# Order of assembly, scores and first tokens in the attention stage of a fused block

### Which function is being tuned?

```python
# xf = layernorm over channels of x: 4 images x 512 channels x 256 positions
e1 = relu(einsum('dc,ncp->ndp', w1, xf) + b1[None, :, None])
e2 = relu(einsum('dc,ncp->ndp', w2, xf) + b2[None, :, None])
assembly = relu(einsum('oc,ncp->nop', w3, xf) + b3[None, :, None])
scores = einsum('ndi,ndj->nij', e1, e2)
attn = softmax(scores, axis=-1)
out = einsum('ncj,nij->nci', xf, attn)
y = alpha[0] * out + assembly          # x = x + y
# then: t = layernorm over channels of x, per token; t = t + experts(layernorm(t))
# experts: rmsnorm * ln_weight, router, top 4 of 16 experts, and a shared expert
```

### What was edited?

The scores alternate between banks ps and pg, and run two tiles ahead; the assembly of tile s+1 comes ahead of the turn and mix of tile s, and the first assembly comes ahead of the first score. The turned tokens alternate between ps and pg too. On DVE, assembly s+1 is added ahead of attention s, and the assembly of tile 5 and the last two row maxima ahead of the first tokens; the total of the absolute values (`abs_sum`) is taken after the first tokens instead of before them. On ACT, `exp(7)` moves up and `make_ternary` of chunks 0 and 1 moves behind the first four tokens. The products are the same ones.

```diff
         def zn_bank(t):
-            return pg if t < GROUP else (pg, pt, ps, pg)[t - GROUP]
+            return (ps, pg)[t % 2] if t < GROUP else (ps, pt, pg, ps)[t - GROUP]
+        def score_ps(s):
+            return (ps, pg)[s % 2][:, 0:SP]
...
             exp(5)
             relu(3)
+            sum_abs(10)
             turned_copy(4)
...
             exp(6)
             turned_copy(5)
+            exp(7)
             hi(0, 2, 0)
-            make_ternary(0)
-
-            exp(7)
             zn_copy(0)
             x_high(0)
-            turned_copy(6)
-            make_ternary(1)
             zn_copy(1)
             x_high(1)
+            turned_copy(6)
...
             x_high(3)
+            make_ternary(0)
+            make_ternary(1)
             make_ternary(2)
...
             def score(s):
                 n, i = divmod(s, 2)
                 pe.wait_ge(e_ready, 2 * n + 2)
-                if s >= 1:
-                    pe.wait_ge(prob_ready, s)
-                T.matmul(ps[:, 0:SP], e12[:, n % 2, 0, i * P:(i + 1) * P], e12[:, n % 2, 1, :],
+                if s >= 2:
+                    pe.wait_ge(prob_ready, s - 1)
+                T.matmul(score_ps(s), e12[:, n % 2, 0, i * P:(i + 1) * P], e12[:, n % 2, 1, :],
                          start=True, stop=True).then_inc(scored, 1)
             def assemble(s):
+                pe.wait_ge(xn_cm_ready, s + 1)
...
             def turn_zn(t):
                 pe.wait_ge(zn_ready, t + 1)
-                if 1 <= t <= GROUP:
-                    pe.wait_ge(zn_cm_ready, t)
-                    pe.wait_ge(x_lo_ready, t)
+                if t < 2:
+                    pe.wait_ge(prob_ready, NT - 1 + t)
+                elif t <= GROUP:
+                    pe.wait_ge(zn_cm_ready, t - 1)
+                    pe.wait_ge(x_lo_ready, t - 1)
                 elif t == GROUP + 1:
                     pe.wait_ge(prob_t_ready, NT)
                 elif t == GROUP + 2:
-                    pe.wait_ge(prob_ready, NT)
+                    pe.wait_ge(zn_cm_ready, GROUP)
+                    pe.wait_ge(x_lo_ready, GROUP)
...
             reduce(0)
+            assemble(0)
             score(0)
+            score(1)
             for s in range(NT):
                 if s + 1 < NT:
-                    score(s + 1)
-                assemble(s)
+                    assemble(s + 1)
                 if s % 2 == 0 and s + 2 < NT:
                     reduce(s // 2 + 1)
+                if s == 6:
+                    turn_zn(0)
+                    turn_zn(1)
                 if s == 7:
-                    route(0)
-                if s >= 6:
-                    turn_zn(2 * (s - 6))
+                    turn_zn(2)
                 turn_prob(s)
                 if s == 0:
                     for t in REST:
                         turn_xn(t)
                 else:
                     mix(s - 1)
+                if s == 6:
+                    route(0)
                 if s == 7:
+                    turn_zn(3)
                     route(1)
-                if s >= 6:
-                    turn_zn(2 * (s - 6) + 1)
+                if s + 2 < NT:
+                    score(s + 2)
             mix(NT - 1)
...
+            add_assembly(0)
             row_max(0)
             row_max(1)
-            add_assembly(0)
-            row_max(2)
-            add_assembly(1)
+            add_assembly(1)
+            row_max(2)
             add_attention(0)
...
-            add_assembly(4)
             add_attention(3)
+            add_assembly(5)
+            row_max(6)
+            token_scales(FIRST)
+            row_max(7)
+            make_tokens(FIRST)
+            add_attention(4)
             dve.wait_ge(abs_ready, 3 * ABS_PARTS)
             V.tensor_reduce(abs_sum[:, :], abs_part[:, :, :], AX.X, ALU.add).then_inc(abs_added, 1)
-            token_scales(FIRST)
-            row_max(6)
+            add_assembly(6)
             dve.wait_ge(abs_summed, 1)
             link(V.tensor_scalar(inv_ws[:, :], abs_all[:, :], 1.0 / (C * W1), QEPS, ALU.mult, ALU.max))
             V.reciprocal(w_scale[:, :], inv_ws[:, :]).then_inc(scale_ready, 1)
-            make_tokens(FIRST)
-            add_assembly(5)
-            add_attention(4)
-            row_max(7)
             lo(0, 1, 0)
             x_low(0)
-            add_assembly(6)
+            x_low(1)
             add_attention(5)
-            x_low(1)
-            x_low(2)
             add_assembly(7)
             add_attention(6)
+            x_low(2)
             x_low(3)
             add_attention(7)
```

More of the change, by code:

```diff
@@ L535, in exp @@
                     act.wait_ge(prob_turned, s - 1)
-                S.activation(prob[:, s % 2, :], ps[:, 0:SP], ACT.Exp,
+                S.activation(prob[:, s % 2, :], score_ps(s), ACT.Exp,
                              bias=nmax[:, s:s + 1], accum_out=psum_row[:, s:s + 1]).then_inc(prob_ready, 1)
@@ L663, in _ @@
             sum_abs(9)
-            sum_abs(10)
             exp(5)
             relu(3)
+            sum_abs(10)
             turned_copy(4)
@@ L1053, in row_max @@
                 dve.wait_ge(scored, s + 1)
-                V.tensor_reduce(nmax[:, s:s + 1], ps[:, 0:SP], AX.X, ALU.max,
+                V.tensor_reduce(nmax[:, s:s + 1], score_ps(s), AX.X, ALU.max,
                                 negate=True).then_inc(max_ready, 1)
@@ L1249, in _ @@
             step(V.tensor_copy(place16[:, :], places[:, :]))
+            add_assembly(0)
             row_max(0)
             row_max(1)
-            add_assembly(0)
+            add_assembly(1)
             row_max(2)
-            add_assembly(1)
             add_attention(0)
+            add_assembly(2)
             row_max(3)
-            add_assembly(2)
             add_attention(1)
+            add_assembly(3)
             row_max(4)
             lo(0, 0, 0)
-            add_assembly(3)
             add_attention(2)
+            add_assembly(4)
             row_max(5)
```

### Where does the old version spend its time?

How to read it: one execution, slowest core, us unless ns; L and a number is a source line. 1 busy time by engine, 2 the same in 40 slices (tenths; PEclk the granted TensorE clock), 3 DMA queues, 4 the chain that set the end, 5 groups by cost and what they waited for, 6 DMA issues and landing times. The chain is left out here.

```text
span 987.7 us, 20741 instructions
## 1 busy us (share of the span) xinstructions
PE 943.7 (96%) x7700; PEld 614.6 (62%) x7701; DVE 635.7 (64%) x1299; ACT 543.2 (55%) x857; POOL 149.1 (15%) x174
## 2 busy tenths in 40 slices
PE   5998999799999999999999999999999999998997
PEld 4545544567866766866667866766784447774453
DVE  5288787457655545555547755754774986668776
ACT  3585786356654554655556754755673403233776
POOL 0000101102220201210201220220123741002000
PEclk9999999999999999999999999999999999999999
DMA  8780645666876566776567876776788730000001
GB/s 282 246 284 1 245 169 160 216 222 216 279 258 208 194 210 206 240 252 220 197 223 246 264 251 216 224 249 221 237 267 251 215 101 3 4 3 1 1 22 65
DMA packets 165567, 181.95 MB, mean 184 GB/s; under 512 B 54769, under 2 KB 133105, under 8 KB 165522
## 3 DMA queue, kind: packets, MB, share of 16 engines
q1 hardware_dynamic: 152882, 147.35, 45.9%
q0 software_dynamic: 9936, 32.12, 9.8%
q10 hardware_dynamic: 2704, 1.87, 0.6%
HBM read 155.09 MB, written 14.68 MB: 172 GB/s over the span
## 5 line engine op out<-in xcount | busy, mean ns | idle before, releaser
L1104 DVE SCALAR_TENSOR_TENSOR w_lo<-raw_first,w_hi 128x1024 f16<-128x1024 f32 x144 | 172.6, 1219 | 55.0 <-ACT w_hi L591 55.0
L858 PE MATMUL pa<-x,w_hi 128*128 128x256 f16 (+2 forms) x576 | 170.6, 296 | 5.6 <-issue 5.6
L860 PE MATMUL pb<-x,w_lo 128*128 128x256 f16 (+2 forms) x576 | 170.6, 296 | 0.0
L859 PE MATMUL pb<-x,w_hi 128*128 128x256 f16 (+2 forms) x576 | 170.6, 296 | 0.0
L858 PE MATMUL pb<-x,w_hi 128*128 128x256 f16 (+2 forms) x576 | 170.6, 296 | 0.0
L859 PE MATMUL pa<-x,w_hi 128*128 128x256 f16 (+2 forms) x576 | 170.6, 296 | 0.0
L860 PE MATMUL pa<-x,w_lo 128*128 128x256 f16 (+2 forms) x576 | 170.6, 296 | 0.0
L1111 DVE SCALAR_TENSOR_TENSOR between<-pb,between 128x320 f32<-128x320 f32 (+1 forms) x144 | 73.9, 513 | 136.8 <-ACT between L595 136.7
L591 ACT ACTIVATE w_hi<-raw_first 128x1024 f16<-128x1024 f32 x144 | 147.8, 1050 | 15.3 <-PE pt L860 12.9
L1104 DVE SCALAR_TENSOR_TENSOR w_lo<-raw_last,w_hi 128x1024 f16<-128x1024 f32 x72 | 87.7, 1218 | 56.4 <-ACT w_hi L591 56.4
L599 ACT CAST early<-between 128x320 f16<-128x320 f32 (+1 forms) x144 | 68.5, 475 | 89.1 <-DVE between L1111 89.1
(11 more groups left out here) (302 smaller groups left out, 1628.5 us busy)
## 6 DMA issues: line engine op xcount, KB each, us to landing
raw_first<-in_gate_up SPq DMA_DIRECT2D x96, 512.0 KB, 4.9
raw_last<-in_gate_up SPq DMA_DIRECT2D x32, 512.0 KB, 4.1
raw_first<-in_down SPq DMA_DIRECT2D x32, 512.0 KB, 4.6
raw_last<-in_down SPq DMA_DIRECT2D x32, 512.0 KB, 3.7
chunks<-in_f SPq DMA_DIRECT2D x16, 704.0 KB, 5.6
slot_y<-chunks POOLq DMA_DIRECT2D x16, 512.0 KB, 3.2
chunks<-in_f SPq DMA_DIRECT2D x6, 768.0 KB, 4.8
raw_first<-in_sgate SPq DMA_DIRECT2D x6, 512.0 KB, 5.8
```

What stands on the lines that cost most here:

```text
L858: T.matmul(out, hi_a, hi_b, start=first, stop=False, **flags)
L859: T.matmul(out, hi_a, lo_b, start=False, stop=False, **flags)
L860: return T.matmul(out, lo_a, hi_b, start=False, stop=last, **flags)
L1104: V.scalar_tensor_tensor(w_lo[:, j % RING, c], raw[j % RING][:, c], W_SCALE, w_hi[:, j % RING, c], ALU.mult, ALU.subtract).then_inc(split_ ...
```

### How fast was the old version?

| what | value |
|---|---|
| time, median of 3 runs | 992.05 us (990.36 to 992.67) |
| the profiled execution, its own time | 989.34 us |
| its span in the trace | 987.7 us |
| PE busy | 943.7 us (96%) |
| PE weight loads, beside it | 614.6 us |
| DVE busy | 635.7 us (64%) |
| ACT busy | 543.2 us (55%) |
| POOL busy | 149.1 us (15%) |
| PE busy from 30 to 40 us | 9.06 us |
| PE busy from 70 to 80 us | 8.42 us |
| PE busy from 80 to 90 us | 8.96 us |
| DVE busy from 60 to 80 us | 18.90 us |
| DMA share from 40 to 50 us | 1.01 |

### What was expected?

The prediction took PE, nearly always busy in the attention stage, as the bound: 3.46 us of gaps plus most of 1.47 us of clock, about 4.9 us, some 2.5 us surviving DVE; 989.6 us, between 986.5 and 992.0 us.

### What happened to the run time?

New time over old: 0.9937, so faster.

The changed kernel takes 984.8 us (median of 11 runs, 982.41 to 986.38) against 991.73 us for the one before (11 runs, 985.27 to 993.38). The ratio is 0.9937, with a 95% interval of 0.9919 to 0.9955: 4.5 to 8.0 us faster.

The account below looks back on a forecast made before the run.

Parts of the forecast that it names:

- the two gaps at the start go, and the clock with them: PE before the first two scores: waits of 1.12 and 2.34 us vanish (3.46 us), plus most of 1.47 us from the clock.
- a new wait of 2 to 3 us at the third turned token: PE near the attention stage's end: the third turned token waits for the first `x_low` on DVE, 2 to 3 us idle.
- of 4.9 us some 2.5 us survive: End of attention stage: DVE ends the fourth `x_low` at about 89.5 us, leaving some 2.5 us of PE's 4.9 us lead.
- The bad case: DVE stalls on POOL's total while three ternary chunks on ACT delay silu; all is given back, time about 993 us.
- The rival: Start put back: order at the stage's end gives the gain; gate product 87.5 to 89 us, at most 1.5 us above after.

Follow-up runs that it names:

- second run: The changed kernel, unchanged, run again for a second trace and a comparison with the kernel before: 985.68 us, ratio 0.9956 (0.9941 to 0.9971).

### Why the prediction fell short

**The main cause.** The kernel became faster because PE stands still less between its first `reduce` and the first product of the shared expert: 3.94 us instead of 8.44 us, which is 4.5 us. The waits before the first two scores (1.12 and 2.34 us) and before the sixth (1.42 us) are gone; the wait of 2.62 us at the second turned token became one of 3.00 us at the third; 0.94 us stayed. In addition the granted clock no longer sinks to 0.50 after the early waits, so that the first assembly takes 3.60 instead of 5.17 us. Together the stretch takes 67.47 us instead of 74.01 (68.87 in a second run). Everything behind it follows: the span less this stretch is 912.9 to 915.7 us in all eight traces taken, whatever the kernel; the lead was 5.58 us at the first gate product, 5.46 us at the first expert product, and 4.5 us at the end of the profiled run. Measured over all runs, the gain is 6.2 us (4.5 to 8.0), and 4.4 us (2.9 to 5.8) in a second comparison.

**Right: the two gaps at the start go, and the clock with them.** The forecast gave 3.46 us for the two waits before the first two scores and most of 1.47 us for the clock. In both traces of the changed kernel the first assembly follows `reduce` without a gap and takes 3.60 us. With the old start put back into the changed kernel the time was 990.39 us, no faster than the kernel before (ratio 1.0011, 0.9996 to 1.0026). The part of the clock at the start was seen by itself in the kernel before with its gaps filled by products that nobody reads: its first assembly took 3.70 us. The time of that run (ratio 0.9984, 0.9965 to 1.0003) leaves open how much of it reaches the end. The Trainium skill, page "TensorE: Matmul & The Clock Gate", section "What's actually happening", has PE's clock at one of two levels, 1.2 GHz after idle time and 2.4 GHz in sustained work; the trace agrees, with 0.50 between 26 and 28 us in the kernel before and 1.00 in the same stretch after.

**Right: a new wait of 2 to 3 us at the third turned token.** It was 3.00 and 2.99 us, for the first `x_low` on DVE, in the two traces. As the prediction said, it takes the place of the 2.62 us before.

**Missed: the sixth score.** The sum had no term for the 1.42 us that the sixth score waited for the exp of the fifth tile, although the second bank takes away that wait just like the early one. The changed kernel with one score bank has exactly this wait again (1.42 us) and one of 1.91 us at the second score, and takes 988.14 us.

**The step that failed: "of 4.9 us some 2.5 us survive".** The forecast went over from PE's waits to DVE's list and let that list take back half of the lead: it put the end of the fourth `x_low` at 89.5 us, 2.4 us sooner than before, and took that for the gain at the gate product. It ended at 86.65 us. The forecast does not write its addition out. Measured, the last row maximum began at 70.16 us, 8 us sooner than before (78.20), and the fourth `x_low` ended 16.5 us later; whether the forecast put the first too late or gave the list behind it too much time stays open. And the gate product is not started by that `x_low` in either kernel: PE's own list is the last to get there (92.86 against 91.92 us before, 87.28 against 86.65 after). DVE does hold PE up, but once and earlier. Its timeline shows no wait from 55.26 us, where PE's mix released it, to the end of the first `x_low` at 79.98 us, and this ends the 3.00 us wait at 80.13 us. From there PE has 7.15 us of products without a gap. So what DVE takes is this wait, which the forecast had already named, and no further 2.5 us. Kept on PE, the forecast's own terms and the one it missed would have given the size: 3.46 us of early waits and 2.62 us at the second turned token go, 1.42 us at the sixth score go too, 2 to 3 us come anew, which makes 4.5 to 5.5 us, and with 1.47 us for the clock 6.0 to 7.0 us, against 6.2 us measured.

The bad case, that DVE stalls on the total over partitions from POOL while three ternary chunks on ACT hold up the first silu, did not come. The total was there when DVE had added assembly 6, and PE shows no wait of over 0.2 us from the gate product at 87.28 to 135.76 us.

**Each of three parts is needed.** The rival, that the order at the end of the stage gives the gain by itself, fell when only the old start was put back (990.39 us, with the gate product at 94.03 instead of 87.28 us). But the start alone does not give it either: in the kernel before, with the first two assemblies ahead of the first two scores, the early gaps were gone and the time was 989.74 us (ratio 0.9998, 0.9978 to 1.0017). The second score then came at 28.34 us, ACT's list behind its exp was late (29.53 us against 26.25 before), and PE waited 2.85 us for ACT's copy at the turn of normalised tile 6, where it had waited 0.94 us. The second bank is what lets both scores stand right behind one assembly. With assembly 5 added behind the tokens again, assembly 7 waited 6.23 us and the time was 988.94 us. A lead on PE reaches the end only if no later wait takes it: undoing the start, the second score bank or the place of assembly 5 gave back 2.8 us or more each, by point values that are uncertain by roughly 2.5 us.

**Open.** The two banks for the turned tokens, the order on ACT and the later `abs_sum` were not undone by themselves, so what they are worth is not known. How often the clock sinks behind the last wait in the changed kernel was not measured: it did in one of two traces, at 1.4 us. So how much of the measured 6.2 us is clock is known for the traces only. In what follows the shared expert, the profiled run after has low clock in the first expert's products (0.47 us each instead of 0.30), and the one before has a gap of 2.11 us shortly behind them instead; why they differ was not tested.

### What carries over to other kernels?

Where one engine is nearly always busy, sum its waits over the stretch that the change touches, before and after, and take the difference; a bound read from a second engine's list deserves trust only if that engine is shown to end last. Here it ended the third turned token's wait, but not the one before the gate product. Ready work in a gap helps only if what the other engines need is not pushed back by it: here it took a second PSUM bank, so that both scores could go out at once. And undoing one part of a change in such a chain can cost as much as the whole change brought (with the start put back alone nothing was left of it), so the prices of its parts are not to be added.

### What did the runs show of the hardware?

The clock's answer to waits of nearly the same length differed between runs. After 2.62 us of standing in the kernel before and after 3.00 us in the first trace of the changed kernel the granted clock stayed at 1.00. Around 2.99 us in the second trace of the same kernel, 3.00 us with the start put back, 2.84 us with one bank, 2.60 us with the gaps filled, and 2.19 us with the start alone, it sank to 0.50. So it did around the early waits of 2.34 us (before), 2.49 us (start put back) and 2.85 us (start alone). The fall came in some runs before the wait was over and in others more than 1 us behind it (stretches of 1 us: length, PE busy (instructions), granted clock, DMA share, GB/s; first the start put back, where the wait ended at 84.11 us, then one bank, where it ended at 82.26 us):

```profile
83.00:84.00 1.00, 0.00 (x0) 0.50 0.00 0
84.00:85.00 1.00, 0.89 (x5) 0.50 0.00 0
...
82.00:83.00 1.00, 0.74 (x7) 1.00 0.00 0
83.00:84.00 1.00, 1.00 (x3) 0.77 0.00 0
84.00:85.00 1.00, 1.00 (x3) 0.50 0.00 0
```

It cost 1.4 us in the second trace of the changed kernel (68.87 against 67.47 us) and 2.8 us with the start put back (9.92 against 7.15 us). A wait of PE therefore had a price of its own length and, in some executions, more on top: 1 to 3 us, as an estimate from these two figures.
